# A two-sequence layer on 8 cores: x after the first half-FFN is no longer formed; 64 more projected columns stand for it

## The edit

x1 is never written: `xN_s` keeps x0. The projection gets 64 more columns, x0 times `Wout` transposed (`NX` 66 to 130), and the sum of squares of x1 is taken as the squares of x0 plus twice a dot product of g with these columns; the same form gives that of x2 with its update. These values (`xy_s`, 128 columns a token, bf16) are stored to HBM for each tile and loaded again two steps ahead of the product step. The pooled sum over x1 is that over x0 plus a pooled g, turned to token-major by PE and multiplied by `Wout`. The last output multiplies g of both half-FFNs by `Wout` at once (128 partitions). ACT's squares of x1 and DVE's 64 half-block adds of each sequence are gone, and each joined stage has one step less. `y0` also goes through HBM.

```diff
-NX = 66
-NA = 82
-NS = NA - FM
-NHS = 12
+NX = 130
+NA = 146
+NY = 128
+NS = NA - NY
+NW = NA + FM
+NHS = 8
...
     def n_steps(si):
-        return NT + lag + 3 if joined(si) else NT + 3
+        return NT + lag + 2 if joined(si) else NT + 3
...
# sync_program: per tile
+        def xy_store(si, t):
+            e.wait_ge(S["v_xw"], 3 * (si * NT + t) + 2)
+            e.dma_start(out=xy_d[si * NT + t], in_=xy_s[:, xy_slot(si, t)]).then_inc(
+                S["d_xy%d" % xy_slot(si, t)], 16)
+        def xy_load(si, k):
+            e.wait_ge(S["d_xy%d" % xy_slot(si, k)], 16 * (xy_stored[si, k] + 1))
+            e.dma_start(out=xy_s[:, k % 2], in_=xy_d[si * NT + k]).then_inc(
+                S["ld_xy%d" % (k % 2)], 16)
...
# tensor_program
+        def correct_tile(t, banks):
+            for b in range(4):
+                c0 = (b % 2) * NW
+                g = gte_s[0:65, blk(4 * t + b)]
+                e.matmul(banks[b // 2][:, c0:c0 + NA], g, wx_s[0:65, D:D + NA], start=True,
+                         stop=True)
+                mm = e.matmul(banks[b // 2][:, c0 + NA:c0 + NW], g[0:FM, :],
+                              eyeb_s[0:FM, 0:FM], start=True, stop=True)
+            mm.then_inc(S["p_wg1"], 1)
...
-            for k in range(NT + 4):
+            for k in range(NT + 3):
...
-                    for u in range(8):
-                        n = 8 * t + u
-                        if 8 * t + u >= 2:
-                            e.wait_ge(S["v_x1"], n - 1)
-                        e.matmul(pb[u % 2][:], gte_s[0:65, blk(4 * t + u // 2)],
-                                 wx_s[0:65, half(u % 2)], start=True, stop=True).then_inc(
-                            S["p_x1"], 1)
...
         def pooled(si, side):
             n = 2 * si + side
+            if side == 1:
+                e.wait_ge(S["v_lo"], NT * (si + 1))
+            for nb in range(NB):
+                mm = e.matmul(pb[nb // 8][:, (nb % 8) * FM:(nb % 8 + 1) * FM],
+                              gte_s[0:FM, blk(nb)], eyeb_s[0:FM, 0:FM], start=True, stop=True)
+                if nb % 8 == 7:
+                    mm.then_inc(S["p_gt"], 1)
...
+            e.wait_ge(S["s_gt"], 4 * (n + 1))
+            e.wait_ge(S["v_gone"], n + 1)
+            for nb in range(NB):
+                mm = e.matmul(pb[6][0:65, 0:H], gtok_s[:, nb, :], er_s[:, nb, 0:H],
+                              start=(nb == 0), stop=(nb == NB - 1))
+            mm.then_inc(S["p_gs"], 1)
...
+            e.wait_ge(S["s_gs"], n + 1)
...
+            for v in range(2):
+                e.matmul(pb[v][0:32, :], wgk_s[0:FM, :], wx_s[0:FM, half(v)],
+                         start=False, stop=False)
+                mm = e.matmul(pb[v][0:32, :], wgk_s[64:65, :], brow_s[:, half(v)],
+                              start=False, stop=True)
             mm.then_inc(S["p_pool"], 1)
...
# products: ext is now 130 columns wide, and g is turned beside it
+                    c0 = 2 * NX + (b % 2) * FM
+                    e.matmul(pb[4 + b // 2][:, c0:c0 + FM], gte_s[0:FM, blk(4 * k + b)],
+                             eyeb_s[0:FM, 0:FM], start=True, stop=True)
...
# outputs
-                e.matmul(pb[2 * (i % 2) + v][:], go_s[:, blk(b)], wx_s[0:64, half(v)],
+                e.matmul(pb[2 * (i % 2) + v][:], gte_s[:, blk(4 * k + b)], wx_s[:, half(v)],
                          start=True, stop=True).then_inc(S["p_o"], 1)
...
# vector_program
-        def updated(si, t, b, banks):
-            for v in range(2):
-                n = 8 * (si * NT + t) + 2 * b + v
-                e.wait_ge(S["p_x1"], n + 1)
-                if b == 0 and v == 0:
-                    e.wait_ge(S["s_sqa"], 4 * (si * NT + t + 1))
-                e.tensor_tensor(out=xN_s[:, 4 * t + b, half(v)], in0=banks[v][:],
-                                in1=xN_s[:, 4 * t + b, half(v)], op=ALU.add).then_inc(
-                    S["v_x1"], 1)
...
# corrected
+            gt = of_block(banks, NW, NA, NW)
+            e.tensor_tensor(out=gt, in0=gt, in1=paired(xy_s[:, slot, :, FM:NY]),
+                            op=ALU.mult).then_inc(S["v_gy"], 1)
+            e.wait_ge(S["v_gy"], q + 1)
+            e.tensor_reduce(out=dot_s[:, 0, :].rearrange("p (a i) -> p a i", i=2), in_=gt,
+                            axis=AX.X, op=ALU.add).then_inc(S["v_xw"], 1)
...
+            def extras(k, h):
...
+                for b in (2 * h, 2 * h + 1):
...
+                    e.scalar_tensor_tensor(out=x2w_s[:, b, 0:NY], in0=ext[:, 0:NY],
+                                           scalar=stats["r1"][:, nb:nb + 1],
+                                           in1=xy_s[:, k % 2, b, :], op0=ALU.mult,
+                                           op1=ALU.add).then_inc(S["v_ext"], 1)
...
# scalar_program, phase_a
-                if 0 <= k - 2 < NT:
-                    t = k - 2
-                    for b in range(4):
-                        e.wait_ge(S["v_x1"], 8 * t + 2 * b + 2)
-                        square("s_sqb", 4 * t + b, "ss1")
...
+            def token_major(side):
...
+                for i in range(4):
+                    e.wait_ge(S["p_gt"], 4 * n + i + 1)
+                    e.activation(out=gtok_s[:, 8 * i:8 * i + 8, 0:FM],
+                                 in_=pb[i].rearrange("p (b n) -> p b n", n=FM), func=AF.Copy,
+                                 bias=0.0, scale=1.0).then_inc(S["s_gt"], 1)
```

More of the change, by code:

```diff
@@ L142, in build_in @@
     er_s = junk_s[:].rearrange("p (b h) -> p b h", h=32)
-    setrow_s = gte_s[96:97, :].bitcast(F32)
-    pb = [stk.enter_context(nc.psum_tensor("pb%d" % i, [128, 512], F32)) for i in range(8)]
+    psum = stk.enter_context(nc.psum_tensor("psum", [128, 8, 512], F32))
+    pb = [psum[:, i, :] for i in range(8)]
     turned = [pb[2][:].bitcast(BF16), pb[3][:].bitcast(BF16)]
-    names = ["ld_eye", "ld_sel", "v_pad", "ld_cols", "ld_inner", "ld_chan", "ld_hb", "ld_win", "ld_wqa", "ld_wka",
-             "ld_rows0", "ld_rows1", "ld_row64", "ld_wout", "ld_woutT", "ld_wqf", "ld_wtT",
+    names = ["ld_eye", "ld_small", "v_pad", "ld_cols", "ld_set", "ld_win",
+             "ld_wqf", "ld_wtT",
              "p_late", "p_xt", "s_xt", "v_xt", "ld_wq", "ld_wk", "ld_wkT", "ld_wt", "ld_wqc", "d_wqc",
@@ L164, in build_in @@
         names += ["ld_xN%d" % t, "ld_xT%d" % t]
+    names += ["d_xy%d" % i for i in range(5)]
     S = {n: stk.enter_context(nc.semaphore("sem_" + n)) for n in names}
     go = stk.enter_context(nc.semaphore("sem_go"))
-    sync_first = ["ld_win", "ld_cols", "ld_wqf", "ld_eye", "ld_inner", "ld_chan", "ld_sel", "ld_hb",
-                  "ld_wka", "ld_rows0", "ld_rows1"]
-    pool_first = ["ld_xN%d" % t for t in range(NT)] + ["ld_wqa", "ld_own", "ld_woutT", "ld_wout", "ld_row64"]
+    sync_first = ["ld_win", "ld_cols", "ld_wqf", "ld_eye", "ld_set"]
+    pool_first = ["ld_xN%d" % t for t in range(NT)] + ["ld_small"]
     others = [n for n in names if n not in sync_first and n not in pool_first]
@@ L291, in build_in @@
                     units[si].append(("o", j - 2, jb))
[L292 to L296, removed]
+                if joined(si) and b == 1 and 0 <= k - lag - 2 < NT:
+                    units[si].append(("w", k - lag - 2, 0))
+                if joined(si) and b == 2 and 0 <= k - lag < NT:
                     units[si].append(("p", k - lag, 0))
+                if joined(si) and b == 3 and 0 <= k - lag - 2 < NT:
+                    units[si].append(("r", k - lag - 2, 0))
     unit_no = {(si,) + u: i for si in units for i, u in enumerate(units[si])}
@@ L305, in releases, with xy_slot @@
             return S["v_x3"], 2 * (4 * (si * NT + k) + b) + 1 + v
[L306 to L310, removed]
+        if kind == "w":
+            return S["v_xw"], 3 * ((si + 1) * NT + k) + 3
+        if kind == "p":
             return S["v_pj"], 2 * ((si + 1) * NT + k) + 2
-        if kind == "p" and v == 1 and k >= 3:
-            return S["s_rr"], (si + 1) * NT + k - 3 + 1
-        return None
+        if kind == "r" and v == 0:
+            return S["s_rr"], (si + 1) * NT + k + 1
+        return None
+    def xy_slot(si, t):
+        return t % 4 if si == 0 else 2 + t % 3
+    xy_stored, stored = {}, [0] * 5
+    for si in range(nseq):
+        for t in range(NT):
+            xy_stored[si, t] = stored[xy_slot(si, t)]
+            stored[xy_slot(si, t)] += 1
     def sync_program(e):
@@ L336, in sync_program @@
         e.dma_start(out=wqc_d, in_=m_s[:, :, 0:D]).then_inc(S["d_wqc"], 16)
-        e.wait_ge(S["d_wqc"], 16)
-        for si in range(nseq):
+        for t in range(NT):
+            xy_store(0, t)
+            if t == 4:
+                e.wait_ge(S["v_y0"], 3)
+                e.dma_start(out=y0_d, in_=m_s[:, :, D:ME]).then_inc(S["d_y0"], 16)
+        for si in range(nseq):
+            if si == 0:
+                for i in range(2):
+                    e.wait_ge(S["d_xy%d" % i], 32)
+            for k in range(2):
+                xy_load(si, k)
             e.wait_ge(S["p_wk"], si + 1)
```

(116 more changed lines are left out.)

471 lines of the change are left out of this document (236 added, 235 removed).

## The program it belongs to

```python
def ffn(x):                       # M = 64 channels, INNER = 16
    s = x @ Win + bin_
    h = relu(s[..., None] * W1 + b1)
    g = einsum('btmh,mh->btm', h, W2) + b2
    return g @ Wout + bout
def attn(x):                      # additive attention, 16 heads of 64
    q, k = x @ Wq + bq, x @ Wk + bk
    q_w = softmax((q @ Wqa + bqa) / 8, axis=1)          # over the tokens
    pooled_q = einsum('bsh,bshd->bhd', q_w, heads(q))
    qk = k * pooled_q
    k_w = softmax((qk @ Wka + bka) / 8, axis=1)
    pooled_k = einsum('bsh,bshd->bhd', k_w, heads(qk))
    return (pooled_k * q) @ Wt + bt + q
x = x + 0.5 * ffn(layernorm(x))   # x0 -> x1
x = x + attn(layernorm(x))        # x1 -> x2
x = x + 0.5 * ffn(layernorm(x))   # x2 -> x3
```

## Where the time went without the edit

| | before |
|---|---|
| median of 3 runs | 918.34 us (917.95 to 918.83) |
| profiled execution, its own time | 918.14 us |
| its slowest core's span | 916.5 us (cores 913.6 to 916.5) |
| granted TensorE clock, mean of that core | 0.811 |
| busy PE, DVE, ACT | 696.2, 526.9, 395.5 us |
| longest groups on the chain of waits | PE `products` 21%, PE inner FFN sum 6%, PE product matrix 5%, DVE `updated` 5% |

### Its profile

One profiled execution on the slowest core, in us unless ns is written; L12 is line 12 of the kernel. 1 busy time (PEld: TensorE's weight loads), 2 busy tenths in 40 slices (PEclk: granted clock), 3 DMA queues, 4 the chain that ended last, 5 costly groups with the idle time before them and its releaser, 6 DMA issues.

```text
span 916.5 us, 15953 instructions; the slowest of 8 cores (913.6 to 916.5 us)
## 1 busy us (share of the span) xinstructions
PE 696.2 (76%) x4952; PEld 333.2 (36%) x5006; DVE 526.9 (57%) x1364; ACT 395.5 (43%) x774; POOL 32.7 (4%) x50
## 2 busy tenths in 40 slices
PE   1367787654759999999999566544679999999975
PEld 1234443312224444444444122212234444444431
DVE  3465678573442245777778666553432256777765
ACT  0765788441201134456666656650202134434341
POOL 1110000000000000000000001000000000000000
PEclk9977767656559999999999655556569999999985
DMA  8999900650900083687686675912600001222225
GB/s 222 131 187 180 144 1 1 93 93 1 184 2 1 10 128 70 128 178 174 144 176 144 114 181 117 162 27 33 153 1 1 1 1 47 93 109 100 93 93 207
DMA packets 30551, 89.91 MB, mean 98 GB/s; under 512 B 3778, under 2 KB 4034, under 8 KB 28804
## 3 DMA queue, kind: packets, MB, share of 16 engines
q0 software_dynamic: 18736, 44.37, 32.9%
q1 hardware_dynamic: 11732, 44.50, 13.1%
HBM read 97.58 MB, written 35.65 MB: 145 GB/s over the span
## 4 chain that ended last, share of the span: by engine, by line
PE 58%; DVE 19%; issue 10%; ACT 6%; DMA 4%; DVEq 1%; ACTq 0%; POOL 0%; POOLq 0%
PE pb L716 21%; PE pb L480 6%; PE pb L686 5%; DVE xN_s L997 5%; PE pb L734 3%; DVE hbuf_s L925 3%; PE pb L725 3%; DMA wxt_s<-woutT_l 3%; ACT junk_s L1315 3%; PE pb L578 2%; DVE r_s L1254 2%; PE pb L719 2%; PE pb L670 2%; PE pb L607 2%; PE pb L765 1%
## 5 line engine op out<-in xcount | busy, mean ns | idle before, releaser
L1315 ACT ACTIVATE junk_s<-xN_s 128x1024 bf16<-128x1024 bf16 x192 | 202.5, 1054 | 138.6 <-DVE xN_s L1189 103.1
L716 PE MATMUL pb<-m_s,xT_s 128*128 128x512 bf16 x986 | 250.5, 378 | 2.2 <-DVE r_s L1254 0.8
L1189 DVE SCALAR_TENSOR_TENSOR xN_s<-pb,stat_r,xN_s 128x512 bf16<-128x512 f32 x128 | 95.3, 749 | 84.7 <-PE pb L725 84.2
L716 PEld LDWEIGHTS pb<-m_s,xT_s 128*128 128x128 bf16 x1024 | 95.9, 97 | 121.5 <-issue 13.3
L480 PE MATMUL pb<-hbuf_s,w2d_s 128*128 128x256 bf16 (+1 forms) x426 | 98.9, 335 | 49.7 <-DVE hbuf_s L925 43.9
L925 DVE TENSOR_SCALAR hbuf_s<-sT_s,inner_s,nb_s 128x256 bf16<-128x256 bf16 (+1 forms) x356 | 102.8, 354 | 27.0 <-ACT sT_s L1333 27.0
L719 PE MATMUL pb<-m_s,xT_s 128*128 128x66 bf16 x512 | 99.0, 193 | 0.9
L1254 DVE TENSOR_TENSOR r_s<-pb,xN_s 128x512 f32<-128x512 f32 x128 | 82.1, 685 | 24.3 <-PE pb L734 24.2
L997 DVE TENSOR_TENSOR xN_s<-pb,xN_s 128x512 bf16<-128x512 f32 x128 | 82.7, 684 | 15.0 <-PE pb L742 9.9
L480 PEld LDWEIGHTS pb<-hbuf_s,w2d_s 128*128 128x128 bf16 x432 | 43.0, 99 | 102.2 <-issue 87.4
L1340 ACT ACTIVATE hbuf_s<-sT_s,inner_s 128x256 bf16<-128x256 bf16 (+1 forms) x76 | 49.2, 647 | 34.8 <-PE pb L480 32.0
(11 more groups left out here) (207 smaller groups left out, 718.5 us busy)
## 6 DMA issues: line engine op xcount, KB each, us to landing
out<-r_s SPq DMA_DIRECT2D x64, 512.0 KB, 3.1
xN_s<-xN POOLq DMA_DIRECT2D x8, 1024.0 KB, 22.4
xT_s<-xT POOLq DMA_DIRECT2D x8, 1024.0 KB, 15.2
xN_s<-xN POOLq DMA_DIRECT2D x16, 512.0 KB, 8.4
r_s<-wqT_l SPq DMA_DIRECT2D x1, 4096.0 KB, 19.4
r_s<-wkT_l POOLq DMA_DIRECT2D x2, 2048.0 KB, 31.4
r_s<-wq_l POOLq DMA_DIRECT2D x2, 2048.0 KB, 17.6
m_s<-wk_l POOLq DMA_DIRECT2D x2, 2048.0 KB, 19.3
```

Of the source, the lines that this page charges most:

```text
L716: e.matmul(out[:], xT_s[:, k, c, blk(b)], m_s[:, c, half(v)], start=(c == 0), stop=False)
L1189: e.scalar_tensor_tensor(out=xN_s[:, nb, half(v)], in0=banks[v][:], scalar=stats["r1"][:, nb:nb + 1], in1=xN_s[:, nb, half(v)], op0=ALU.mu ...
L1315: e.activation(out=junk_s[:], in_=xN_s[:, nb, :], func=AF.Square, bias=0.0, scale=1.0, accum_out=stats[key][:, nb:nb + 1]).then_inc(S[name ...
```

## A guess before measuring

The bound was taken to change by stage: no engine full in the input stage, then PE the limit; PE in the product stages. Sum: 918 - 27 - 2 - 20 + 9 + 4 + 14 = 896 us, range 875 to 917.

## Timing with the edit

Slower: a run takes 1.2% more time than it did.

The changed kernel takes 930.06 us (median of 4 runs, three of them 929.46 to 930.09) against 918.59 us before: ratio 1.0124, 95% interval 1.0104 to 1.0144, slower by 11.5 us where 896 us was forecast. The fourth run took 989.58 us with the cores of one die at a lower granted clock (0.77 to 0.80), and such slow runs are left out of every ratio here. The profiled execution took 930.09 us (slowest core's span 928.5 us, granted clock 0.841, 0.811 before).

A forecast was written before the change was run, and what follows sets the result against it.

The forecast's parts named there:

- the start: Work ahead of the first projection: the prediction gave it no term in its sum, so no change.
- the joined stage's middle and tail: Second sequence's joined stage: -2 us where PE column changes nearly cancel; about -20 us in the tail, 514 to 618 us.
- the products: Product steps: PE gains 1.1 us a tile from added columns, +9 us in the last stage, +4 early in the joined.
- the pooling: Two pooling stages: added small matmuls, evictions, 512-column matmuls and a wider product matrix, about 7 us each, +14 us.
- the input stage: First sequence: squares and adds leave ACT and DVE, PE becomes the limit, about 14.5 us a tile; about -27 us.
- the drain: End of the input stage: shorter by one step, counted with 3 us over 7 tiles in the -27 us.
- the reload of x: Joined stage's tail: it and the FFN chain stay, so the tail falls by only about 20 us.
- The slower case: Input tiles not shortened by PE at half clock, tail still waiting for the reload: about 938 us, chance of slower 0.13.
- its +33 us: The slower case's added costs, set against savings of only -5 and -8 us, giving about 938 us.

## Review

### Why the prediction was wrong

The forecast was 896 us (875 to 917), faster by over 0.2% with a chance of 0.84; measured were 930.06 us, slower by 11.5 us. The main cause is that the change pays four prices on the path that sets the end, 52.8 us together, for a saving of about 41 us. The kernel without the four took 877.3 us against 917.8. The four are the start signal that waits behind a blocked DMA queue (14.2 us when only the signal is moved), the wider extra columns of the product blocks (11.7), the added matmul that turns g in each product block (14.2) and the pooled g of the four softmaxes (12.4). The step that failed outright is the start, which the forecast had at nothing. Between the forecast change of -22 us and the measured one of +12.0 us of the spans lie 34 us: the start 11.3, the joined stage's middle and tail 10.2, the products 6.0, the pooling 5.8, the input stage 1.8, and -1.1 in the last outputs. Point by point:

- **The start, 0 in the sum, measured +11.3 us.** The prediction took the work ahead of the first projection as unchanged. The change loads an 8 KB selector by GpSimd's queue ahead of five other small loads. GpSimd then stood 20.6 us at the sixth load, counted with the first tile of x, with the go signal behind it, and DVE began at 33.1 us where it had begun at 10.5. The kernel before with this one load moved took 930.5 us, 12.5 us more, so a load of 8 KB was enough. What makes the queue stand at that load was not tried; the count of loads alone does not, as the kernel before took six at once.
- **The input stage, predicted -27 us, measured -25.2.** The mechanism was right: adds (22%) and squares (12%) stood on the chain of the kernel before from 95 to 161 us, and after the change PE holds more than half of it. The sum came out in part by luck. The prediction had 3 us over 7 tiles and 6 us for the drain. Measured were 4.0 us a tile (17.7 to 13.7), but over the last four tiles alone (15.7 us in all), 0.7 us over the first ones, and 8.8 us for the drain. In those first tiles the DMA engines were busy throughout in both kernels (share 1.06 before, 1.07 after); whether they set the pace there was not tried.
- **Products, predicted 1.1 us a tile, +9 us in the last stage and +4 in the first steps of the joined one; measured +12.4 and +6.6.** A mis-sized term. Counting columns gave 0.27 us a block; PE paid 0.47. The wider columns cost about their count: without seven eighths of them the kernel was 11.7 us faster. The 64-column matmul that turns g was put at 27 ns and costs 0.22 us: without it the kernel was 14.2 us faster. It brings a weight load of 0.09 us of its own between other short stretches, and the gaps ahead of it and behind it are each about one weight load longer than the columns. That the loads are the reason is read from these gaps; no run varied them alone. The Trainium skill, "TensorE: Matmul & The Clock Gate", section "LDWEIGHTS (loading the stationary operand)", puts a weight load at its columns over 1.2 GHz whatever the contraction, which is an estimate of 107 ns for 128 columns. The trace has 92 ns for 64 rows and 96 to 98 ns for 97 and 128 rows: it agrees that fewer rows save next to nothing, and its durations, which count here, are about a tenth shorter.
- **The joined stage's middle and tail, predicted -2 and -20 us, measured +1.7 and -13.5.** Mis-sized, because the added columns are paid there too: in the kernel without the four prices the two are 3.5 and 16.4 us shorter than before. In the tail the last two tiles' projections of 146 columns take 3.7 and 4.0 us, where with 82 columns they took 2.2. The prediction had the reload of x stay as a limit there. The kernel before did wait for it once on its chain (8.5 us at 566 us), but the chains of the changed kernel and of that without the four prices hold no reload in the tail. What holds it is spread over many groups, the largest of them time in which the engine waits for nothing that the profile shows (17%), the inner sum of the FFN (14 to 15%) and the projections (12%).
- **Pooling, predicted +14 us for both sequences, measured +19.8.** Mis-sized. Without the pooled g the kernel was 12.4 us faster, 3.1 us a softmax. In the kernel without all four prices the two pooling stages are still 7.0 us longer than before, with the wider product matrix in them; the prediction had put all of it at 14.
- **The slower case.** It was given 0.13 with 938 us and another mechanism: an input stage that does not shorten and a tail that keeps waiting for the reload. Neither happened; the kernel became slower from the start-up and from PE work in stages where little or nothing was removed. That 930 us is near 938 is luck: the case called the input stage's clock half, where its own row has 0.70, and its +33 us is 6 us more than the added costs of the sum (9 + 4 + 14).

Of the 41 us saved without the four prices, 4.4 are the first projection, which starts at 37.8 us with the signal moved and at 42.2 us in the kernel before. Apart from the start, the misses have one step in common: the removed work was on ACT and DVE, which stood on the chain in the input stage and in the tail of the joined one, and the added work was on PE, which holds most of the chain in the other stages, where each short matmul was priced by its columns.

### What to carry to other kernels

Price an added short matmul that stands between other short ones by a run without it, and not by its columns: with a weight load of its own it cost eight times as much here. Find out for each stage whether the removed engine is the one that ends the waits there. When a change touches loads at the start, follow the start signal: an engine that issues DMAs can stand at one of them, and whatever others wait for should be signalled ahead of that. The prices of four separate additions added up here (52.5 us one by one, 52.8 together), so each could be read from a kernel without it.

### What the runs showed of the hardware that was not expected

- GpSimd took one load of 2 MB (the first tile of x, 2 MB read and 1 MB written as bf16) and four small ones at once, then stood 20.6 us at the next. It went on at 27.8 us; the load of 2 MB had taken 23.6 us to land, from 3.8 to 27.4 us. In the kernel before it took six at once and stood at the seventh, until 28.6 us; there the same load took 24.5 us, from 3.8 to 28.3 us. With the signal given first it stood at the same load (15.8 us, to 27.4 us): the end of the stand hardly moved, only what waited behind it. In these three kernels and in the kernel before with the selector load moved, the stand ended 0.3 to 0.4 us after the first tile of x had landed; that the landing ends it is read from these times and was not tried.
- The mean granted clock rose from 0.811 to 0.841 and the kernel was slower all the same. In the last tiles of the input stage it rose from 0.70 to 0.77, with PE busy 81% of the time where it had been 76%; the product stages, at 0.98 to 1.00 already, grew.
- A matmul of 64 columns with a weight load of 64 rows between a 130-column and a 512-column one cost 0.22 us at full clock, 14.2 us over 64 of them.
